# Experts' up and gate products with (expert, rank) on the partitions, router weights spread over partitions through DRAM

### Which function is being tuned?

```python
logits = jnp.einsum('bnd,de->bne', x, gate_w)
topv, topi = jax.lax.top_k(logits, K)              # K = 2
w = jax.nn.softmax(topv, axis=-1)
u = jnp.einsum('bnd,edr->bner', x, Wu)             # E = 8, R = 64, D = 256
v = jnp.einsum('bnd,edr->bner', x, Wv)
s = jax.nn.silu(u) * v
Y = jnp.einsum('bner,erd->bned', s, Wo)
y_sel = jnp.take_along_axis(Y, topi[..., None], axis=2)
out = jnp.einsum('bnkd,bnk->bnd', y_sel, w)
...
x = x + gb * _L0_ffn_ref(h, L0_ffn_gate_w, L0_ffn_Wu, L0_ffn_Wv, L0_ffn_Wo)
```

### What was edited?

The up and gate products are made with the weights stationary and the 256 tokens of the pair as moving columns, so that (expert, rank) lies on the partitions from the start: a call of `experts_up` now makes two groups of six matmuls with 256 columns in place of six with 512. The eight transpositions of activations per pair (`experts_transposed`) are gone; in their place two small ones turn the router's dense weights (256 tokens x 8 experts) into 8 rows. ScalarE copies these rows to SBUF, SyncE writes them to a DRAM scratch (8 KB), and two loads read them back with each row repeated on 64 partitions (512 KB in `wB`). GpSimd multiplies by `wB` in part 5 of the step, both halves together; ScalarE and VectorE split in parts 6 to 8; the down product moves from parts 8 and 9 to 9 and 10, and the last sum and the product ahead of it from part 10 to 11.

```diff
+        w_scr = nc.dram_tensor("w_scr", [NEXP, 2 * P], F32, kind="Internal").ap()
+        wB = sb("wB", [P, 4, 2 * P])
+        sT_hi = sb("sT_hi", [P, 4, 2 * P], F32R)
+        sT_lo = sb("sT_lo", [P, 4, 2 * P], F32R)
+        y32 = s_act[:, 1, :].rearrange("p (i d) -> p i d", i=2)
+        wT = g32[0:NEXP, 0, :]
...
+                if on(p - 2):
+                    wait_apart(sp, wt_evac, p - 1, settled)
+                    wait_apart(sp, wb_in, 32 * (p - 2), settled)
+                    sp.dma_start(w_scr, wT).then_inc(w_out, 16)
...
+                if on(p - 2):
+                    wait_apart(sp, w_out, 16 * (p - 1), settled)
+                    wait_apart(sp, s3_done, 2 * (p - 2), settled)
+                    for half in range(2):
+                        sp.dma_start(wB[half * RANK:(half + 1) * RANK, :, :],
+                                     bass.AP(w_scr.tensor, half * 2 * P, [[0, RANK], [4 * P, 4], [1, 2 * P]])
+                                     ).then_inc(wb_in, 16)
...
+                own = slice(i * P, (i + 1) * P)
                 for e in range(4):
-                    mm = split_mm(ps_d[1][:, i * DIM:(i + 1) * DIM], (sT_hi[:, i, e, :], sT_lo[:, i, e, :]),
+                    mm = split_mm(ps_d[1][:, i * DIM:(i + 1) * DIM], (sT_hi[:, e, own], sT_lo[:, e, own]),
...
-            def experts_transposed(p, i):
-                pe.wait_ge(s3_done, 2 * p + i + 1)
-                if i == 0:
-                    pe.wait_ge(s1_done, 2 * p + 2)
-                else:
-                    pe.wait_ge(sT_split, 2 * p + 1)
-                for e in range(4):
-                    mm = nc.tensor.transpose(ps_d[1][:, e * P:(e + 1) * P], s_act[:, i, e * P:(e + 1) * P],
-                                             ident[:, :])
-                mm.then_inc(sT_done, 1)
+            def weights_transposed(p):
+                pe.wait_ge(w_done, p + 1)
+                pe.wait_ge(s1_done, 2 * p + 2)
+                for i in range(2):
+                    mm = nc.tensor.transpose(ps_d[1][0:NEXP, i * P:(i + 1) * P], wexp[:, i, :], ident[:, :])
+                mm.then_inc(wt_done, 1)
...
-                bank_left(p, (sT_split, 2 * done(p - 5)), (oT_split, done(p - 5)), (v_evac, p))
+                bank_left(p, (wt_evac, done(p - 5)), (oT_split, done(p - 5)), (v_evac, p))
...
-                for kk in range(CH):
-                    mm = split_mm(ps_d[1 - n][:, :],
-                                  (g_hi[:, kk, i * P:(i + 1) * P], g_lo[:, kk, i * P:(i + 1) * P]),
-                                  w(2048 + 1024 * n + 512 * kk, ER), kk == 0, kk == CH - 1)
+                for e in range(2):
+                    for kk in range(CH):
+                        mm = split_mm(ps_d[1 - n][:, e * 2 * P:(e + 1) * 2 * P],
+                                      w(2048 + 1024 * n + 512 * kk + (2 * i + e) * P, P),
+                                      (g_hi[:, kk, :], g_lo[:, kk, :]), kk == 0, kk == CH - 1)
                 mm.then_inc(uv_done, 1)
...
-                    if t in (0, 2) and on(p - 2):
-                        experts_transposed(p - 2, t // 2)
+                    if t == 1 and on(p - 2):
+                        weights_transposed(p - 2)
...
-                    if t in (8, 9) and on(p - 2):
-                        down(p - 2, t - 8)
+                    if t in (9, 10) and on(p - 2):
+                        down(p - 2, t - 9)
...
+            def wt_copy(p):
+                act.wait_ge(wt_done, p + 1)
+                nc.scalar.activation(wT, ps_d[1][0:NEXP, 0:2 * P], ACT.Copy).then_inc(wt_evac, 1)
+
             def s_copy(p, i):
-                act.wait_ge(sT_done, 2 * p + i + 1)
+                act.wait_ge(s3_done, 2 * p + i + 1)
                 wait(act, down_done, p)
-                nc.scalar.activation(sT_hi[:, i, :, :].rearrange("p e t -> p (e t)"), ps_d[1][:, :],
+                nc.scalar.activation(sT_hi[:, 2 * i:2 * i + 2, :].rearrange("p e t -> p (e t)"), s_act[:, i, :],
...
-                wait(act, s1_done, 2 * p + i)
-                nc.scalar.activation(th[:, :], ps_d[1][:, :], ACT.Tanh, scale=0.5).then_inc(th_done, 1)
+                wait(act, sT_split, 2 * (p - 1) + i + 1)
+                if i == 1:
+                    wait(act, res_done, p)
+                nc.scalar.activation(s_act[:, i, :], ps_d[1][:, :], ACT.Tanh, scale=0.5).then_inc(th_done, 1)
...
-                    if t in (0, 2) and on(p - 2):
-                        s_copy(p - 2, t // 2)
+                    if t == 1 and on(p - 2):
+                        wt_copy(p - 2)
+                    if t in (6, 7) and on(p - 2):
+                        s_copy(p - 2, t - 6)
...
+                        wait(act, w_out, 16 * (p - 1))
...
-                wait(dve, s3_done, 2 * p)
+                wait(dve, wt_done, p)
...
-                wait(dve, sT_done, 2 * (p - 1) + i + 1)
-                nc.vector.scalar_tensor_tensor(out=s_act[:, i, :], in0=th[:, :], scalar=1.0, in1=ps_d[1][:, :],
+                nc.vector.scalar_tensor_tensor(out=s_act[:, i, :], in0=s_act[:, i, :], scalar=1.0, in1=ps_d[1][:, :],
...
-                low_part(flat(sT_lo[:, i, :, :]), ps_d[1][:, :], flat(sT_hi[:, i, :, :]), sT_split)
+                part = slice(2 * i, 2 * i + 2)
+                low_part(flat(sT_lo[:, part, :]), s_act[:, i, :], flat(sT_hi[:, part, :]), sT_split)
...
-                    if t in (0, 2) and on(p - 2):
-                        s_low(p - 2, t // 2)
+                    if t in (7, 8) and on(p - 2):
+                        s_low(p - 2, t - 7)
...
-                    if t == 10 and on(p - 2):
+                    if t == 11 and on(p - 2):
...
             def expert_weight(p, i):
                 pool.wait_ge(s2_done, 2 * p + i + 1)
-                pool.wait_ge(w_done, p + 1)
-                nc.gpsimd.tensor_tensor(s_act[:, i, :].rearrange("p (e r) -> p e r", e=NEXP),
-                                        s_act[:, i, :].rearrange("p (e r) -> p e r", e=NEXP),
-                                        view(wexp[:, i, 0:1], [(1, NEXP), (0, RANK)]),
+                pool.wait_ge(wb_in, 32 * (p + 1))
+                nc.gpsimd.tensor_tensor(s_act[:, i, :], s_act[:, i, :],
+                                        wB[:, 2 * i:2 * i + 2, :].rearrange("p e t -> p (e t)"),
                                         ALU.mult).then_inc(s3_done, 1)
...
-                    if t == 0 and on(p - 2):
-                        expert_weight(p - 2, 1)
+                    if t == 5 and on(p - 2):
+                        for i in range(2):
+                            expert_weight(p - 2, i)
...
-                    if t == 10 and on(p - 2):
+                    if t == 11 and on(p - 2):
...
-                    if t == 14 and on(p - 1):
-                        expert_weight(p - 1, 0)
```

More of the change, by code:

```diff
@@ L187, in adaln_block @@
         wexp = sb("wexp", [P, 2, NEXP])
-        th = sb("th", [P, ER])
         s_act = sb("s_act", [P, 2, ER])
-        y32 = sb("y32", [P, 2, DIM])
-        sT_hi = sb("sT_hi", [P, 2, 4, P], F32R)
-        sT_lo = sb("sT_lo", [P, 2, 4, P], F32R)
+        wB = sb("wB", [P, 4, 2 * P])
[3 more added lines that the diff above has]
+        wT = g32[0:NEXP, 0, :]
         gates8 = view(o_grp[0:batches, 0, 0, 0:1], [(1, 3 * DIM)])
@@ L237, in adaln_block @@
         uv_done = sem("uv_done")
-        sT_done = sem("sT_done")
+        wt_done = sem("wt_done")
+        wt_evac = sem("wt_evac")
+        w_out = sem("w_out")
+        wb_in = sem("wb_in")
         down_done = sem("down_done")
@@ L585, in o_transposed @@
                 pe.wait_ge(osum_done, 2 * p + 2)
-                bank_left(p, (v_evac, done(p + 4)), (sT_split, 2 * done(p - 1)))
+                bank_left(p, (v_evac, done(p + 4)), (wt_evac, done(p - 1)))
                 for k in range(CH):
@@ L1155, in experts_out @@
                 wait(dve, res_done, p)
-                nc.vector.tensor_tensor(y32[:, :, :], ps_d[1][:, :].rearrange("p (i d) -> p i d", i=2),
+                nc.vector.tensor_tensor(y32, ps_d[1][:, :].rearrange("p (i d) -> p i d", i=2),
                                         view(gates[:, u % 2, DIM:DIM + 1], [(0, 2), (1, DIM)]),
@@ L1312, in last_sum @@
                 pool.wait_ge(y_done, p + 1)
-                nc.gpsimd.tensor_tensor(x_res[:, u % 2, :, :], x_res[:, u % 2, :, :], y32[:, :, :],
+                nc.gpsimd.tensor_tensor(x_res[:, u % 2, :, :], x_res[:, u % 2, :, :], y32,
                                         ALU.add).then_inc(res_done, 1)
```

### Where does the old version spend its time?

The page is one execution under the profiler, slowest core; times in us unless marked ns, Lnnn a source line. Parts: engine busy times, 40 slices in busy tenths (PEclk is TensorE's granted clock), DMA queues, the critical chain, the costliest instruction groups (busy, mean ns, idle before and its releaser), DMA issues.

```text
span 2504.5 us, 69348 instructions
## 1 busy us (share of the span) xinstructions
PE 2439.1 (97%) x25064; PEld 2177.9 (87%) x25064; DVE 2110.0 (84%) x5471; ACT 1650.6 (66%) x3559; POOL 1224.2 (49%) x1235
## 2 busy tenths in 40 slices
PE   4899999999999999999999999999999999999997
PEld 4788898898898898889889889889889889889886
DVE  5678888888888888888888888888888888888884
ACT  4466666666676676666667666666666666666652
POOL 4345455455455455455455455445445545545432
PEclk8689999999999999999999999999999999999999
DMA  8544654554654654653553564464464464464410
GB/s 157 86 73 79 101 77 82 102 79 79 103 82 78 100 85 78 97 89 77 94 89 79 92 97 72 90 99 73 87 100 76 85 101 77 83 101 77 73 40 24
DMA packets 226866, 213.69 MB, mean 85 GB/s; under 512 B 47184, under 2 KB 217816, under 8 KB 226528
## 3 DMA queue, kind: packets, MB, share of 16 engines
q1 hardware_dynamic: 226528, 209.26, 49.6%
HBM read 80.90 MB, written 22.37 MB: 41 GB/s over the span
## 4 chain that ended last, share of the span: by engine, by line
PE 94%; DVE 2%; DMA 1%; POOL 1%; issue 1%; SPq 1%; ACT 0%; POOLq 0%; DVEq 0%; ACTq 0%
PE ps_o L695 18%; PE ps_d L478 14%; PE ps_d L479 12%; PE ps_d L480 12%; PE ps_o L706 6%; PE ps_s L675 5%; PE ps_m L655 5%; PE ps_s L677 5%; PE ps_m L657 4%; PE ps_d L618 3%; PE ps_d L558 3%; PE ps_o L713 2%; PE ps_o L699 2%; PE ps_d L610 2%; PE ps_d L589 1%; PE ps_d L524 1%
## 5 line engine op out<-in xcount | busy, mean ns | idle before, releaser
L1056 DVE TENSOR_REDUCE mx<-ps_m 128x16 f32<-128x512 f32 x1024 | 698.8, 683 | 51.4 <-PE ps_m L657 46.8
L829 ACT ACTIVATE probs<-ps_s 128x512 f32<-128x512 f32 x1024 | 592.9, 592 | 156.6 <-PE ps_s L677 153.5
L695 PE MATMUL ps_o<-v_blk,probs 128*128 128x68 f32 x4096 | 660.8, 279 | 1.9 <-DVE o_grp L1074 1.1
L695 PEld LDWEIGHTS ps_o<-v_blk,probs 128*128 128x128 f32 x4096 | 555.3, 194 | 2.7 <-issue 1.5
L655 PE MATMUL ps_m<-KS,QS 96*128 96x128 bf16 x2048 | 345.9, 222 | 18.3 <-ACT KD L809 16.7
L675 PE MATMUL ps_s<-QS,KS 106*128 106x128 bf16 x2048 | 349.3, 224 | 2.0 <-DMA QS<-mT 2.0
L1306 POOL TENSOR_TENSOR s_act<-s_act,wexp 128x512 f32<-128x512 f32 x128 | 133.5, 1043 | 443.9 <-DVE wexp L1139 281.7
L657 PE MATMUL ps_m<-KD,QS 96*128 96x128 bf16 x2048 | 341.5, 220 | 0.0
L677 PE MATMUL ps_s<-QS,KD 106*128 106x128 bf16 x2048 | 341.1, 220 | 0.0
L675 PEld LDWEIGHTS ps_s<-QS,KS 106*128 106x128 bf16 x2048 | 190.5, 100 | 94.8 <-issue 81.6
L1074 DVE TENSOR_TENSOR o_grp<-ps_o,rsum 128x320 f32<-128x320 f32 x512 | 251.6, 491 | 17.5
(11 more groups left out here) (139 smaller groups left out, 6537.6 us busy)
## 6 DMA issues: line engine op xcount, KB each, us to landing
KS<-parts SPq DMA_DIRECT2D x384, 128.0 KB, 4.7
QS<-parts SPq DMA_DIRECT2D x384, 128.0 KB, 6.2
gates<-g_scr SPq DMA_DIRECT2D x64, 384.0 KB, 3.7
v_dil<-v_scr SPq DMA_DIRECT2D x256, 68.0 KB
x_in<-in_L_attn_x_dram SPq DMA_DIRECT2D x64, 256.0 KB, 4.2
x_res<-in_L_attn_x_dram SPq DMA_DIRECT2D x64, 256.0 KB, 2.7
out_dram<-x_res SPq DMA_DIRECT2D x64, 256.0 KB, 4.7
QS<-mT SPq DMA_DIRECT2D x256, 20.0 KB
```

The costliest lines, as they stand in the source:

```text
L695: mm = nc.tensor.matmul(bank[:, at:at + 4 * VW], pr[:, 1, :], v_blk[:, i, k * HP + j, :, :].rearrange("p g w -> p (g w)"), start=True, sto ...
L829: nc.scalar.activation(probs[:, t % PROBS, :, :, :].rearrange("p k n q -> p (k n q)"), ps_s[t % 2][:, :], ACT.Exp).then_inc(exp_done, 1)
L1056: nc.vector.tensor_reduce(mx[:, i, j, :, :].rearrange("p k s -> p (k s)"), ps_m[t % 2][:, :].rearrange("p (s n) -> p s n", n=ND), AX_X, AL ...
```

### How long did it take before?

| | before |
|---|---|
| median of 3 runs | 2508.55 us |
| profiled execution, its time / its span | 2506.25 us / 2504.5 us |
| busy: PE, PEld, DVE, ACT, POOL | 97%, 87%, 84%, 66%, 49% |
| granted TensorE clock, mean of the span | 0.981 |
| chain that ended last | PE 94%, DVE 2%, DMA 1%, POOL 1%, others 1% or less |
| DMA | 213.69 MB, 85 GB/s on average, main queue 49.6% of 16 engines |
| one multiplication by router weights on POOL, L1306, 128x512 | 1043 ns, 128 times |

### What did the forecast say?

The prediction took TensorE's time to bound the kernel. From 2508.5 us it took off 36 us of TensorE's work and gave back 8 us for the end that nothing hides: 2481 us, range 2456 to 2512.

### Did it help?

The edit cost 17.7% of the run time.

The changed kernel takes 2949.76 us (median of 4 runs, 2946.32 to 2950.13) against 2507.0 us of the kernel before (median of 4 runs): 1.1765 times as long, with a 95% interval of 1.1751 to 1.1779. It is slower by 443 us, where 28 us less (36 saved, 8 given back) had been forecast.

The account below looks back on a forecast made before the run.

Parts of the forecast that it names:

- Hidden in the steady state: Weights' way through DRAM: store 4.5 us, load 3.7, two GpSimd multiplications of 1.04, about 10.3 us, hidden except after the last pair.
- 12 us of slack: The five parts of a 38 us step before ScalarE's split, about 12 us, were to cover the 10.3 us through DRAM.
- three parts between ScalarE's split and the down product: In each step the down product was to have three parts more than the about 12 us before ScalarE's split.
- strongest way to a slower kernel: Queued loads, late weights, ScalarE holding exponentials and TensorE 1.1 us a pair: 70 us, about 2550 us; chance of slower 0.16.
- prices of TensorE's work: Up and gate calls 1.52 us for 1.48, adding 10 us; transpositions of 63 us replaced by small ones of 17 us.
- unhidden end: After the last pair nothing hides the way through DRAM, which gives back about 8 us.
- 36 us saved on TensorE: TensorE's work over 64 pairs: 63 us of transpositions gone, less 17 for small ones and 10 for the new products.
- TensorE sets the time: Whole kernel: TensorE is busy for 97% of the span and carries 94% of the chain that ended last.

### Why was the prediction wrong?

The main cause: the way of the router weights through DRAM puts the multiplication, the two splits and the down product at later places of engines that run in order, and there they come late and stand ahead of work that TensorE needs. In a step in the middle of the run ScalarE stood 2.7 us for the weighted products, the copies of near keys behind it (`KD`, which TensorE's score products read) came late, TensorE waited 0.44 + 4.43 us for ScalarE, and then ran at half clock, which cost 2.8 us more. In the mean a step took 44.4 us where it had taken 37.3 us, and the steps make 436 of the 443 us lost. With a multiplication by a constant tile, so that no weights are awaited, and all else as changed, the kernel took 2785.01 us. With the multiplication, the splits, the down product and the last sum put back to their old places as well, it took 2537.52 us. Taken away in this order, the late weights are worth 165 us and the later places 247 us; some 30 us above the 2507.0 us of the kernel before remain.

- **"Hidden in the steady state": wrong, and the step that failed.** The prediction had the weights' way through DRAM end before any engine needs it, in every step but the last. It summed a store of 4.5 us, a load of 3.7 us and two multiplications of 1.04 us into 10.3 us and held them against the 12 us of five parts of a step. In the step that was read, 16.0 us passed from the small transpositions to the end of the two multiplications. The load's 3.7 us was taken from the row of another transfer, and the sum had nothing for what would be ahead of this one. Here SyncE first issued four loads of near values, 2.4 us, and the weights then landed up to 8.7 us after their issue. With those loads issued ahead of the weights' wait they landed in 3.7 to 4.9 us, and the kernel took 2790.55 us: this order of issue was worth 159 us.
- **The 12 us of slack were slack for ScalarE alone.** ScalarE did come to its first split 11.8 us after it began to copy the weights' rows. But GpSimd was at other work until 0.3 us before that, with the multiplications (1.27 us each, not 1.04) still to come, so even weights that were never awaited brought only 2785.01 us. With the loads ahead and the multiplication ahead of that work it was 2719.09 us. There ScalarE hardly waited for the weighted products (15.6 us in all), and TensorE still waited 1.7 us a pair for the near keys.
- **The moved down product was not priced at all.** In the kernel before, it is what TensorE does while ScalarE ends the near keys. Moving only the down product, and the output behind it, one part later in the kernel before costs 67 us (2575.03 us). The prediction counted the three parts between ScalarE's split and the down product as room, and not what the move took away.
- **The strongest way to a slower kernel was named, but by another path and priced far too low.** It had loads queue behind others, the weights come late, and ScalarE, running in order, hold its exponentials and with them TensorE by 1.1 us a pair, for 2550 us. The late weights and the hold of ScalarE are what was measured. But TensorE waited 39 us in all for exponentials and 256 us for the near keys, which were not named; the hold was 4.9 us in the step that was read, and the fall of the clock behind it, 2.8 us, was missing.
- **The prices of TensorE's work were right.** Twelve matmuls of 256 columns took 1.52 us and two small transpositions 0.22 us, and with the late works at their old places TensorE's own work fell by the 36 us that were summed. The unhidden end came out at 9 us against 8, in part by luck: for the last pair the same way took 10.0 us against 10.3, but the store in it took 1.3 us and not 4.5, and the load 4.3 us and not 3.7.
- **The 36 us saved on TensorE did not shorten the kernel.** That TensorE sets the time because it is busy for 97% of the span is a mean. Around the parts from which the transpositions were taken VectorE is busy for 5.86 of 6.00 us in the kernel before. With the old places put back the kernel stayed 1.4% above the one before: TensorE came sooner and waited there for VectorE, 0.7 us a pair by the profile's rows and 0.9 us from start to start. In that run VectorE was also held by GpSimd's multiplication, for 0.9 us a step, so how much of the 36 us remains without this is not settled.

The near keys are only the first of several ways. With their copies put ahead of the splits and the weights as late as ever, the wait for them fell from 256 to 12 us, and the kernel still took 2910.58 us, because VectorE was held by its own split. With the weights early as well it was 2716.83 us, no better than without that move (2719.09 us): short waits on VectorE and ScalarE took its place. What of the 247 us belongs to the late multiplication and splits and what to the late down product was not separated in the changed kernel, and neither was the half clock, which can't be held still while the waits change.

### What carries over to other kernels?

Before a stage is moved to a later place, ask of every engine that runs in order what stands behind the moved work, and of the engine that sets the time what the moved work had been covering. Price a transfer by what is ahead of it in its queue when it is issued, not by its own row. On an engine whose clock falls when it stands, a wait of a few microseconds in each turn costs more than itself: here 4.9 us of waits brought 2.8 us of half clock.

### What was not expected of the hardware?

- A transfer that leaves most DMA engines idle can hold up a larger one that is issued behind it. The second of two loads of 256 KB landed 8.7 us after its issue behind four loads of 68 KB, with 0.16 of the DMA engines busy while it was awaited; with those four issued well ahead, such loads landed in 3.7 to 4.9 us. That it is the few engines, and not the order alone, is read from the 0.16 and was not tested.
- TensorE's clock fell not only behind one wait of 4.4 us. With the weights early and the near keys copied first, it went to 0.50 after TensorE had stood 0.62 and 0.71 us in two neighbouring rows of 2 us. With only the down product moved in the kernel before, one wait of 0.87 us in a step left it at 1.00.
- With the late works put back to their old places and no weights awaited, a VectorE operation of two elements per partition took 1.07 us in place of 0.16 while GpSimd ran a multiplication of 1.29 us, and ended with it. The Trainium skill, "SBUF — State Buffer", section "Who interferes with whom", says that a VectorE instruction with two inputs in SBUF takes a read port that it shares with GpSimd, and that this port pair is an exclusive lock; these two rows agree. VectorE's part of the split fits it too: in the changed kernel it took 1.04 us on average (0.68 at the least) with both inputs in SBUF, in the kernel before 0.68 us with one of them in PSUM.
